# A window-attention layer on one core: the score projection as four 64-row, 64-column products side by side instead of one block-diagonal product

## The chip, the cores and the metric

The kernel runs on one core of one Trainium2 chip. The metric is the device time of one execution in microseconds (us), over three runs of the same kernel. A core has five engines that run their own instruction streams and meet through semaphores: TensorE (PE in the profile, its weight loads PEld), VectorE (DVE), ScalarE (ACT), GpSimd (POOL) and SyncE (SP), which here starts the loads. TensorE writes to PSUM, which has eight banks of 128 partitions by 512 fp32 columns.

## The reference, cut to what matters

Input `x` is 8 images of 64 channels, 256 by 256, all fp32. The first layer, for each image:

```
qk = conv1x1(x, qk_w, qk_b); q, k = split(qk);  v = conv1x1(x, v_w, v_b)
attn = softmax(einsum('ntc,nsc->nts', windows(q), windows(k)) * SCALE)     # 8x8 windows: 64 tokens, 64 channels
attn_out = conv1x1(from_windows(attn @ windows(v)), out_w, out_b) * gate   # gate: from the mean of x over the image
ms  = conv1x1(relu(conv3x3(x, ms1_w)), ms2_w)
x1  = x + attn_out + ms
out = x1 + fc2(gelu(fc1(layernorm_over_channels(x1))))
```

The second layer takes a Hartley transform of that output, keeps 20 by 20 modes, mixes channels per mode, transforms back and blurs. The change touches only the first layer.

## The kernel before, in words

**Tiling.** The 8 images are four pairs. The 64 channels of the first image of a pair lie on partitions 0 to 63, those of the second on 64 to 127. A pair is worked through in 32 strips of 8 rows by 256 columns, so a strip has 32 windows of 8 by 8 pixels; 128 strips in all. `xt` holds the strip as loaded, `xw` the same pixels in window order, in four quarters of 8 windows (512 pixels).

**Work of a strip.** The query and key projections are folded into one 64 by 64 matrix: `g = g_w^T xw + g_b`, and the scores of a window are `g^T xw`. `g_w` is that matrix twice on the diagonal of a 128 by 128 array with zeros elsewhere, so one product of 128 rows by 512 pixels does a quarter for both images. In the order of TensorE's stream, the pieces are called in this text as follows.

- V0, V1 (`project_values`): values of windows 0 to 15 and 16 to 31, 32 small products each.
- G0 to G3 (`project_scores`): the projection of one quarter each.
- S0, S1 (`scores`): the scores of 16 windows each, 32 products of 64 by 64.
- Z (`components`): the first transform of the strip two before, 8 products of 512 columns that run in pairs.
- C (`convolve`): the 3x3 convolution, 9 taps of 8 products on tiles of 64 rows by 32 columns.
- F0, F1 (`feed_forward`): fc1 of the strip before. P0, P1 (`transpose_probs`): transposes of the softmax. H (`convolved`): ms2. A (`attended`): attention times values, added to H.
- T0, T1 (`token_major`): transposes of the left and right half of `x1`.

TensorE's order in a strip before: V0, G2, G3, S0, Z, S1, V1, C (2 taps), F0, C (1), F1, C (6), P0, P1, H, A, then G0 of the next strip, T0, G1 of the next strip, T1.

**The other engines.** ScalarE evacuates PSUM: `scores_in` moves a G from its bank to `g` and adds the bias `g_b`, `values` moves V, `token_major` moves T, `columns` moves Z, `transposed` moves P, `relu` makes `hid` from C; `gelu`, `exponentials` and `gap_sum` read SBUF. VectorE, in order: `moments(1)`, `maxima(0)` and `shifted(0)` (which read S0), `variance(1)`, `maxima(1)`, `shifted(1)`, `denominators`, `scaled(0)`, `scaled(1)` (which read F0 and F1 and make the input of gelu), `residual(0)`, `residual(1)` (which read A and make `x1`), `moments(0)`, `variance(0)`. GpSimd takes the power for the layer norm, multiplies the softmax by its reciprocal sum and makes the next `xw`.

**What sets the order.** Each engine's order is written out by hand in its own `strip` function; semaphores named after the step tell when a bank or a buffer may be used (`g_ok[j]`: ScalarE has emptied G j; `s_sub[q]`: VectorE has read S q for the last time; `x1_ok[q]`: residual q is done; `h2_ok`: scaled is done). The tables `B_G`, `B_V`, ... say which of the eight banks each step uses; a step that takes a bank over waits for whoever empties it. Strips run in hardware loops of 6 (first and last pair) or 8 (the pairs between) strips written out. Going round such a loop happens 14 times, and between pairs `turn` computes the gate, 3 times after the first.

Of the kernel before, what the change touches and what calls it, by code (L numbers as in the profile page):

```python
# [29 lines left out]
ALU = mybir.AluOpType  # L30
# [20 lines left out]
CH = 4  # L51
# [62 lines left out]
def conv_layer_then_hartley_kernel(nc, t, out):  # L114
# [6 lines left out]
    with top:  # L121
# [30 lines left out]
def prepare(nc, t, x_pair, keep):  # L152

    with ExitStack() as ctx:
# [101 lines left out]
        def _(v):  # L256
# [7 lines left out]

            for tile in (fc2_w, same_w, g_w):
                v.memset(tile[:], 0.0)
# [5 lines left out]
            v.wait_ge(pe, 1)  # L272
            for a in range(2):
                s = slice(a * C, a * C + C)
                v.tensor_scalar(g_w[s, s], pA[s, 0:C], SCALE, None, ALU.mult)
            v.tensor_scalar(g_b[:], pA[:, 2 * C:2 * C + 1], SCALE, None, ALU.mult)
# [32 lines left out]
def main(nc, t, x_pair, comps, keep):  # L309

    with ExitStack() as ctx:
# [61 lines left out]
        B_T = ((6, 7), (2, 3))  # L373

        consts_in, zero_row, half_set = sem("consts_in"), sem("zero_row"), sem("half_set")
# [4 lines left out]
        xw_ok = sems("xw_ok", CH)  # L380
        g_ps, g_ok = sems("g_ps", CH), sems("g_ok", CH)
        v_ps, v_ok = sems("v_ps", 2), sems("v_ok", 2)
# [163 lines left out]
        def _(sc):  # L546
            def scores_in(j, n1):
                sc.wait_ge(g_ps[j], n1)
                sc.activation(g[:, 8 * j:8 * j + 8].rearrange("c k w -> c (k w)"), bank[B_G[j]][:],  # L549
                              ACT.Identity, bias=g_b[:]).then_inc(g_ok[j], 1)  # L550

# [53 lines left out]
            def strip(n1, par, s, following, since=2, until=2):  # L605
                c2, c1, c0, cn = counts(sc, n1)
                if since >= 2:
                    gelu(1, c2)
                scores_in(2, c0)
                scores_in(3, c0)  # L610
                values(0, c0)
                if since >= 2:
                    columns(0, c2)
                exponentials(0, c0)
                if since >= 2:
                    columns(1, c2)
                values(1, c0)
                if since >= 2:
                    store(c2)
                exponentials(1, c0)  # L620
                if following is not None:
                    gap_sum(s, c0)
                relu(c0)
                transposed(0, c0)
                transposed(1, c0)
                if since >= 1:
                    gelu(0, c1)
                token_major(0, par, c0)
                if until >= 2:
                    scores_in(0, cn)  # L630
                token_major(1, par, c0)
                if until >= 2:
                    scores_in(1, cn)

            def turn(pair, n):

                sc.wait_ge(gate_pe, pair * 3 + 1)
                for a in range(2):
                    last = sc.activation(hidden[:, a:a + 1], bank[4 + a][0:SE, 0:1], ACT.Relu, bias=se1_b[:],
                                         scale=1.0 / (H * W))  # L640
                last.then_inc(gate_act, 1)
                sc.wait_ge(gate_pe, pair * 3 + 2)
                sc.activation(gate[:], bank[5][:, 16:18], ACT.Sigmoid, bias=se2_b[:]).then_inc(gate_act, 1)

            def drain(n1):
                gelu(1, n1 - 2)
                columns(0, n1 - 2)
# [15 lines left out]
        def _(v):  # L663
# [82 lines left out]
            def turn(pair, n):  # L746
# [13 lines left out]
                for a in range(2):  # L760
                    s = slice(a * C, a * C + C)
                    last = v.tensor_tensor(val_w[s, :], bank[4][s, a * C:a * C + C], vw_plain[s, :], ALU.mult)
                last.then_inc(pair_w, 1)
# [12 lines left out]
        def _(p):  # L776
# [24 lines left out]
            def scores(q, n1):  # L801

                for j in (2 * q, 2 * q + 1):
                    p.wait_ge(g_ok[j], n1)
# [88 lines left out]
            def strip(n1, par, s, following, since=2, until=2):  # L893
                c2, c1, c0, cn = counts(p, n1)
                if since >= 1:
                    p.wait_ge(x1_ok[1], c1)
                project_values(0, c0)
                if since >= 1:
                    p.wait_ge(t_ok[0][0], c1)
                project_scores(2, c0)  # L900
                if since >= 1:
                    p.wait_ge(t_ok[0][1], c1)
                project_scores(3, c0)
                scores(0, c0)
                if since >= 1:
                    for a in range(2):
                        p.wait_ge(t_ok[1][a], c1)
                if since >= 2:
                    for q in range(2):
                        p.wait_ge(f_ok[q], c2)  # L910
                    components(0, par)
                    components(1, par)
                scores(1, c0)
                p.wait_ge(v_ok[0], c0)
# [9 lines left out]
                if since >= 1:  # L924
                    feed_forward(0)
                convolve(taps_order[2:3], par)
                p.wait_ge(v_ok[1], c0)
                if since >= 1:
                    feed_forward(1)
                convolve(taps_order[3:9], par).then_inc(c_ps, 1)  # L930
                for a in range(2):
                    p.wait_ge(s_sub[1][a], c0)
                transpose_probs(0, c0)
                p.wait_ge(h_ok, c0)
                transpose_probs(1, c0)
                if since >= 1:
                    p.wait_ge(h2_ok[0], c1)
                    p.wait_ge(h2_ok[1], c1)
                convolved(0)
# [3 lines left out]
                if until >= 2:  # L943
                    project_scores(0, cn)
                token_major(0, c0)
                if until >= 2:
                    project_scores(1, cn)
                token_major(1, c0)

            def turn(pair, n):  # L950

                if not isinstance(n, int) or n > 0:
                    p.wait_ge(x1_ok[1], n)
                p.wait_ge(gate_dve, pair * 3 + 1)
                p.sem_inc(ready, 1)
                for a in range(2):
                    s = slice(a * C, a * C + C)
                    last = mm(bank[4 + a][0:SE, 0:1], se1_t[s, :], gap[s, :])
                last.then_inc(gate_pe, 1)
                p.wait_ge(gate_act, pair * 2 + 1)  # L960
                mm(bank[5][:, 16:18], se2_t[:].rearrange("o a c -> o (a c)"), hidden[:]).then_inc(gate_pe, 1)
                p.wait_ge(gate_dve, pair * 3 + 2)
                p.sem_inc(ready, 1)
                for a in range(2):
                    last = mm(bank[4][:, a * C:a * C + C], gate_wide[:, a, :], ident[0:C, 0:C])
                last.then_inc(gate_pe, 1)
# [446 lines left out]
```

## Time and profile before

| | before |
|---|---|
| time, median of 3 runs | 4834.49 us (4827.79 to 4836.44) |
| the profiled execution: its own time | 4838.45 us |
| its span, first to last instruction | 4836.6 us |
| TensorE busy | 4342.4 us (90%) |
| VectorE busy | 3108.9 us (64%) |
| ScalarE busy | 2741.4 us (57%) |
| GpSimd busy | 1580.4 us (33%) |
| mean granted TensorE clock | 0.963 |

The strips fill the span from about 110 us to 4150 us; ahead of them stand the weight preparation and the first gate, behind them the mixing of modes and the way back. Consecutive matmuls overlap in the records, so the length of a block of work is best read from its start to the start of the next block, and the time from a block's start to the end of its last record is what a waiting engine sees.

### The profile page before, as it was taken

How to read it: one execution, taken by the hardware profiler on the slowest of the kernel's cores; microseconds unless marked ns; L12 is line 12 of the kernel's file. 1: busy time of each engine (PE TensorE's matmuls, PEld its weight loads, DVE VectorE, ACT ScalarE, POOL GpSimd, SP SyncE). 2: the span in 40 equal slices, each digit the busy share in tenths (PEclk: the TensorE clock that was granted, in tenths of full speed). 3: DMA queues.
4: the chain of work that ended last, by engine and by line, in shares of the span. 5: the costliest groups of instructions: out<-in, count | busy, mean ns of one | idle time of the engine just before them, and what ended most of it. 6: DMA issues, size and time to landing. Idle time of an engine off the chain costs nothing. (4 is left out here: it accounts for less than half of the span.)

```text
span 4836.6 us, 224558 instructions
## 1 busy us (share of the span) xinstructions
PE 4342.4 (90%) x98530; PEld 2602.7 (54%) x98530; DVE 3108.9 (64%) x12792; ACT 2741.4 (57%) x4580; POOL 1580.4 (33%) x1335
## 2 busy tenths in 40 slices
PE   0899999999999999989999999999999999457998
PEld 0555555555555555555555555555555555226766
DVE  0576776777767676767676767777777777226433
ACT  4566666666666566656566656656566555102444
POOL 2333333333333333434333333333333434000000
PEclk9999999999999999999999999999999999666999
DMA  8222222222222222222222222211111111673999
GB/s 282 98 92 90 92 92 82 85 91 92 92 90 92 73 92 92 92 78 94 83 92 90 94 90 76 89 58 58 58 58 58 58 55 50 204 268 99 340 340 336
DMA packets 286095, 549.54 MB, mean 114 GB/s; under 512 B 14864, under 2 KB 229296, under 8 KB 270448
## 3 DMA queue, kind: packets, MB, share of 16 engines
q1 hardware_dynamic: 198608, 480.00, 28.3%
q10 hardware_dynamic: 84768, 55.06, 4.6%
q8 instruction: 778, 12.75, 1.1%
q0 software_dynamic: 1792, 0.52, 0.2%
q14 instruction: 149, 1.22, 0.1%
HBM read 358.30 MB, written 176.16 MB: 111 GB/s over the span
## 5 line engine op out<-in xcount | busy, mean ns | idle before, releaser
L504 POOL TENSOR_TENSOR rstd<-vare,minus_half 128x16 f32<-128x16 f32 x256 | 742.3, 2900 | 2145.0 <-DVE vare L703 2145.0
L778 PE MATMUL bank<-xt,conv_w 64*32 64x512 f32 (+1 forms) x18432 | 1112.5, 594 | 4.3 <-issue 3.2
L712 DVE SCALAR_TENSOR_TENSOR act_h<-bank,rstd,ffn_b 128x64 f32<-128x64 f32 x4096 | 797.5, 274 | 7.3 <-PE bank L778 5.8
L721 DVE SCALAR_TENSOR_TENSOR x<-bank,x_b,xt 128x512 f32<-128x512 f32 x512 | 350.7, 744 | 659.5 <-PE bank L778 659.5
L571 ACT ACTIVATE hid<-bank,conv_b 128x512 f32<-128x512 f32 x256 | 161.9, 684 | 919.5 <-PE bank L778 919.5
L690 DVE BATCH_NORM_STATS2 stats<-x1t 128x6 f32<-128x64 f32 x4096 | 543.9, 211 | 185.1 <-ACT x1t L584 106.3
L508 POOL TENSOR_TENSOR prob<-prob,rden 128x512 f32<-128x512 f32 x512 | 517.9, 1043 | 316.3 <-DVE rden L683 316.3
L778 PEld LDWEIGHTS bank<-xt,conv_w 64*32 64x32 f32 x18432 | 380.6, 105 | 414.5 <-issue 375.7
L778 PE MATMUL bank<-xw,g_w 128*128 128x512 f32 x1024 | 550.3, 641 | 22.9 <-POOL xw L512 17.5
L667 DVE TENSOR_REDUCE mx<-bank 128x8 f32<-128x512 f32 x512 | 329.6, 685 | 267.6 <-PE bank L778 267.4
L778 PE MATMUL bank<-x1t,colb 128*64 128x512 f32 x1024 | 470.8, 603 | 6.7 <-ACT act_h L589 6.7
L778 PE MATMUL bank<-act_h,colb 128*64 128x512 f32 x1024 | 471.0, 603 | 0.0
L584 ACT ACTIVATE x1t<-bank 128x512 f32<-128x512 f32 x512 | 277.9, 595 | 236.0 <-PE bank L887 226.8
L549 ACT ACTIVATE g<-bank,g_b 128x512 f32<-128x512 f32 x512 | 342.0, 695 | 115.9 <-PE bank L778 115.9
L778 PEld LDWEIGHTS bank<-ffn_w,x 64*64 64x64 f32 x16384 | 271.5, 134 | 233.2 <-issue 231.8
L778 PEld LDWEIGHTS bank<-xw,g 64*64 64x64 f32 x16384 | 266.2, 135 | 215.5 <-issue 215.3
L778 PE MATMUL bank<-val_w,xw 64*64 64x64 f32 x16384 | 308.7, 224 | 78.9 <-issue 75.8
L778 PEld LDWEIGHTS bank<-val_w,xw 64*64 64x64 f32 x16384 | 278.4, 138 | 102.7 <-issue 102.3
L673 DVE TENSOR_TENSOR prob<-bank,mx 128x512 f32<-128x512 f32 x512 | 326.8, 679 | 0.0
L856 PE MATMUL bank<-ident,prob 128*128 128x128 f32 x2048 | 279.8, 280 | 49.8 <-ACT hid L571 49.8
L778 PE MATMUL bank<-ffn_w,x 64*64 64x64 f32 x16384 | 312.5, 222 | 13.1 <-issue 12.1
L856 PEld LDWEIGHTS bank<-ident,prob 128*128 128x128 f32 x2048 | 219.4, 141 | 188.6 <-issue 108.6
(142 smaller groups left out, 6205.8 us busy)
## 6 DMA issues: line engine op xcount, KB each, us to landing
xt<-in_x SPq DMA_DIRECT2D x240, 640.0 KB, 5.0
out<-stage SPq DMA_DIRECT2D x256, 512.0 KB, 8.0
xg<-in_x SPq DMA_DIRECT2D x96, 1024.0 KB, 8.3
mode_columns<-zs ACTq DMA_DIRECT2D x256, 160.0 KB
work<-mode_columns SPq DMA_DIRECT2D x40, 1024.0 KB, 10.8
xs<-in_x SPq DMA_DIRECT2D x8, 4096.0 KB, 20.2
w<-in_w ACTq DMA_DIRECT2D x2, 6400.0 KB, 54.3
xt<-in_x SPq DMA_DIRECT2D x8, 1152.0 KB, 5.5
```

The lines of the kernel that those rows point to most:

```text
L504: pool.tensor_tensor(rstd[:, q], vare[:, q], minus_half[:], ALU.pow).then_inc(rstd_ok[q], 1)
L508: pool.tensor_tensor(prob[:, q, a], prob[:, q, a], rden[:, q, a].unsqueeze(2).to_broadcast([128, 8, 64]), ALU.mult).then_inc(s_nrm[q][a], 1)
L549: sc.activation(g[:, 8 * j:8 * j + 8].rearrange("c k w -> c (k w)"), bank[B_G[j]][:], ACT.Identity, bias=g_b[:]).then_inc(g_ok[j], 1)
L571: last = sc.activation(hid[:, a], bank[B_C[a]][:], ACT.Relu, bias=conv_b[:])
L584: sc.activation(x1t[par][:, q, 4 * k:4 * k + 4].rearrange("w h c -> w (h c)"), bank[B_T[q][k]][:], ACT.Identity).then_inc(t_ok[q][k], 1)
L667: v.tensor_reduce(mx[:, q, a], bank[B_S[q][a]][:].rearrange("w (k s) -> w k s", k=8), AX_X, ALU.max)\
L673: v.tensor_tensor(prob[:, q, a], bank[B_S[q][a]][:].rearrange("w (k s) -> w k s", k=8), mx[:, q, a].unsqueeze(2).to_broadcast([128, 8, 64] ...
L690: last = v.bn_stats(stats[:, q, h, a, :], x1t[par][:, q, h, a * C:a * C + C])
L712: last = v.scalar_tensor_tensor(out=act_h[:, q, h, a * C:a * C + C], in0=bank[B_F[q][a]][:, h * C:h * C + C], scalar=rstd[:, q, h, a:a + 1 ...
L721: last = v.scalar_tensor_tensor(out=x1[:, :, at], in0=bank[B_A[q][k]][:].rearrange("c (h w) -> c h w", h=WS), scalar=x1_b[:], in1=xt[par][ ...
L778: return p.matmul(o, l, r, start=start, stop=stop, skip_group_check=True)
L856: last = p.transpose(bank[B_P[q][a]][:, 128 * m:128 * m + 128], prob[:, q, a, 2 * m:2 * m + 2, :].rearrange("w k s -> w (k s)"), ident[:])
```

## The change

The score projection no longer uses a 128 by 128 block-diagonal matrix. `g_w` is now 128 by 64, the same 64 by 64 matrix once for each image. `project_scores(j)` for j = 0, 1 issues four products of 64 rows, 64 columns and 512 pixels, one to each quadrant of the array: row half a is the image, column half b a quarter of the windows, k = j + 2 (a xor b). The two row halves write different banks. So a call covers two quarters of both images, and there are two calls per strip where there were four. The results of the second column half lie on partitions of the other image, so `scores_in` sorts them back with four activations of 64 partitions each, where it had one of 128 for a quarter.

Both calls now stand at the end of the strip before, and banks and order follow: V0 takes banks 0 and 1 from G0, S1 takes 4 and 5 from G1. TensorE's new order is V0, Z, S0, S1, V1, C (2), F0, C (2), F1, C (5), P0, P1, H, A, G0, T0, T1, G1. On ScalarE the second gelu moves from the start of the next strip to stand beside the first, and the two `columns` stand together. VectorE's and GpSimd's order stay.

```diff
@@ prepare / keep
-        g_w = keep_sb("g_w", [128, 128])
+        g_w = keep_sb("g_w", [128, C])
@@ main
-        B_G = (0, 1, 6, 7)
-        B_V = ((4, 5), (4, 5))
-        B_S = ((0, 1), (6, 7))
+        B_G = ((0, 1), (4, 5))
+        B_V = ((0, 1), (0, 1))
+        B_S = ((6, 7), (4, 5))
         B_Z = (2, 3)
-        B_C = (0, 1)
+        B_C = (6, 7)
         B_F = ((2, 3), (4, 5))
-        B_P = ((6, 7), (0, 1))
+        B_P = ((0, 1), (6, 7))
@@ scalar: scores_in
-                sc.activation(g[:, 8 * j:8 * j + 8].rearrange("c k w -> c (k w)"), bank[B_G[j]][:],
-                              ACT.Identity, bias=g_b[:]).then_inc(g_ok[j], 1)
+                for a in range(2):
+                    for b in range(2):
+                        k = j + 2 * (a ^ b)
+                        last = sc.activation(g[a * C:a * C + C, 8 * k:8 * k + 8].rearrange("c k w -> c (k w)"),
+                                             bank[B_G[j][a]][b * C:b * C + C, :], ACT.Identity,
+                                             bias=g_b[b * C:b * C + C])
+                last.then_inc(g_ok[j], 1)
@@ tensor: project_scores
-                p.wait_ge(xw_ok[j], n1)
-                mm(bank[B_G[j]][:], g_w[:], xw[:, 8 * j:8 * j + 8].rearrange("c k w -> c (k w)")).then_inc(g_ps[j], 1)
+                for k in (j, j + 2):
+                    p.wait_ge(xw_ok[k], n1)
+                p.sem_inc(ready, 1)
+                for b in range(2):
+                    for a in range(2):
+                        k, c, o = j + 2 * (a ^ b), slice(a * C, a * C + C), slice(b * C, b * C + C)
+                        last = mm(bank[B_G[j][a]][o, :], g_w[c, :],
+                                  xw[c, 8 * k:8 * k + 8].rearrange("c k w -> c (k w)"))
+                last.then_inc(g_ps[j], 1)
@@ tensor: strip
-                if since >= 1:
-                    p.wait_ge(x1_ok[1], c1)
+                p.wait_ge(g_ok[0], c0)
                 project_values(0, c0)
...
-                project_scores(2, c0)
...
-                project_scores(3, c0)
-                scores(0, c0)
...
                     components(0, par)
                     components(1, par)
+                if since >= 1:
+                    for k in range(2):
+                        p.wait_ge(t_ok[0][k], c1)
+                scores(0, c0)
                 scores(1, c0)
...
                     project_scores(0, cn)
                 token_major(0, c0)
+                token_major(1, c0)
                 if until >= 2:
                     project_scores(1, cn)
-                token_major(1, c0)
```

On TensorE, at the seam between two strips (`probT,val` is A, `xw,g_w` is G, `ident,x` is T, `val_w,xw` is V, `xw,g` is S, `colb` is Z), before:

```order
L778 MATMUL bank<-probT,val 64x8x8 x64
L778 MATMUL bank<-xw,g_w 128x512
L887 MATMUL bank<-ident,x 128x128 x8
L778 MATMUL bank<-xw,g_w 128x512
L887 MATMUL bank<-ident,x 128x128 x8
L778 MATMUL bank<-val_w,xw 64x64 x32
L778 MATMUL bank<-xw,g_w 128x512 x2
L778 MATMUL bank<-xw,g 64x64 x32
L778 MATMUL bank<-x1t,colb 64x512
L778 MATMUL bank<-act_h,colb 64x512
```

And after the change, the same seam:

```order
L777 MATMUL bank<-probT,val 64x8x8 x64
L777 MATMUL bank<-xw,g_w 64x512 x4
L893 MATMUL bank<-ident,x 128x128 x16
L777 MATMUL bank<-xw,g_w 64x512 x4
L777 MATMUL bank<-val_w,xw 64x64 x32
L777 MATMUL bank<-x1t,colb 64x512
L777 MATMUL bank<-act_h,colb 64x512
```

The four single G products became two groups of four, both ahead of V0; T0 and T1 stand together, and S0 stands behind Z, beside S1.

On ScalarE, the same seam before (`x1t<-bank` evacuates T, `g<-bank` evacuates G, `act_h<-act_h` is gelu, `val<-bank` evacuates V):

```order
L589 ACTIVATE act_h<-act_h 128x1024
L584 ACTIVATE x1t<-bank 128x512 x2
L549 ACTIVATE g<-bank,g_b 128x512
L584 ACTIVATE x1t<-bank 128x512 x2
L549 ACTIVATE g<-bank,g_b 128x512
L589 ACTIVATE act_h<-act_h 128x1024
L549 ACTIVATE g<-bank,g_b 128x512 x2
L555 ACTIVATE val<-bank 128x512 x2
L595 ACTIVATE zs<-bank 128x512
```

And after it:

```order
L593 ACTIVATE act_h<-act_h 128x1024 x2
L588 ACTIVATE x1t<-bank 128x512 x2
L551 ACTIVATE g<-bank,g_b 64x512 x4
L588 ACTIVATE x1t<-bank 128x512 x2
L551 ACTIVATE g<-bank,g_b 64x512 x4
L559 ACTIVATE val<-bank 128x512 x2
L599 ACTIVATE zs<-bank 128x512 x2
```

Four activations of `g` per strip became eight of half the partitions; the second gelu went ahead of the T evacuations.

## Rows read from the trace of the kernel before

**Rows 1.** The page, section 1: busy time of each engine.

```profile
PE 4342.4 (90%) x98530; PEld 2602.7 (54%) x98530; DVE 3108.9 (64%) x12792; ACT 2741.4 (57%) x4580; POOL 1580.4 (33%) x1335
```

**Rows 2.** Timeline of TensorE, one strip: start, us, line, what, [idle before].

```profile
2001.07 2.10 PE L778 MATMUL bank<-probT,val 64*64 64x64 f32 x128
2003.10 1.13 PE L778 MATMUL bank<-xw,g_w 128*128 128x512 f32 x2
2004.06 1.04 PE L887 MATMUL bank<-ident,x 128*128 128x128 f32 x8
...
2005.80 1.04 PE L887 MATMUL bank<-ident,x 128*128 128x128 f32 x8
2006.76 1.16 PE L778 MATMUL bank<-val_w,xw 64*64 64x64 f32 x64
2007.85 1.98 PE L778 MATMUL bank<-xw,g_w 128*128 128x512 f32 x4
2009.77 1.16 PE L778 MATMUL bank<-xw,g 64*64 64x64 f32 x64
2010.86 0.64 PE L778 MATMUL bank<-x1t,colb 128*64 128x512 f32 x1
...
2014.44 1.16 PE L778 MATMUL bank<-xw,g 64*64 64x64 f32 x64
2015.42 1.11 PE L778 MATMUL bank<-val_w,xw 64*64 64x64 f32 x60
...
2017.17 1.95 PE L778 MATMUL bank<-xt,conv_w 64*32 64x512 f32 x32
...
2030.12 1.11 PE L778 MATMUL bank<-hid,ms_w 32*64 32x512 f32 x16
2031.17 2.10 PE L778 MATMUL bank<-probT,val 64*64 64x64 f32 x128
```

**Rows 3.** Timeline of TensorE: H of the first and of the last strip.

```profile
158.46 1.11 PE L778 MATMUL bank<-hid,ms_w 32*64 32x512 f32 x16
...
4121.13 1.11 PE L778 MATMUL bank<-hid,ms_w 32*64 32x512 f32 x16
```

**Rows 4.** Timeline of ScalarE in the strip of rows 2.

```profile
2005.13 1.08 ACT L584 ACTIVATE x1t<-bank 128x512 f32<-128x512 f32 x2 [1.54 <-PE bank L887]
2006.10 0.69 ACT L549 ACTIVATE g<-bank,g_b 128x512 f32<-128x512 f32 x1
...
2009.35 1.28 ACT L549 ACTIVATE g<-bank,g_b 128x512 f32<-128x512 f32 x2
2010.49 1.11 ACT L555 ACTIVATE val<-bank 128x512 f32<-128x512 f32 x2
```

**Rows 5.** Timeline of VectorE in the strip of rows 2.

```profile
2002.30 2.73 DVE L721 SCALAR_TENSOR_TENSOR x<-bank,x_b,xt 128x512 f32<-128x512 f32 x4 [4.58 <-PE bank L778]
...
2011.00 1.29 DVE L667 TENSOR_REDUCE mx<-bank 128x8 f32<-128x512 f32 x2 [0.18 <-PE bank L778]
2012.20 1.28 DVE L673 TENSOR_TENSOR prob<-bank,mx 128x512 f32<-128x512 f32 x2
...
2014.00 0.17 DVE L703 TENSOR_TENSOR vare<-dsq,msum 128x16 f32<-128x16 f32 x1
...
2018.07 1.27 DVE L680 TENSOR_REDUCE den<-prob 128x8 f32<-128x512 f32 x2
...
2020.97 6.23 DVE L712 SCALAR_TENSOR_TENSOR act_h<-bank,rstd,ffn_b 128x64 f32<-128x64 f32 x32
```

**Rows 6.** Groups by line and shape: an activation of 64 partitions; columns: busy us, mean ns.

```profile
L1150 ACT ACTIVATE work<-tb 64x80 f32<-64x80 f32 x40 | 9.6, 239 | 246.6 <-PE tb L1202 246.4
```

**Rows 7.** Timeline of TensorE: pauses with no releaser, in a strip at 385 us and at a loop's end.

```profile
385.11 0.39 PE L778 MATMUL bank<-xw,g 64*64 64x64 f32 x10 [1.59 <-issue]
...
565.00 1.16 PE L778 MATMUL bank<-val_w,xw 64*64 64x64 f32 x64 [2.56 <-issue]
566.09 3.62 PE L778 MATMUL bank<-xw,g_w 128*128 128x512 f32 x4
```

More of the change, by code:

```diff
@@ L263, in link @@
                 v.wait_ge(dve, steps[0])
-            for tile in (fc2_w, same_w, g_w):
+            for tile in (fc2_w, same_w):
                 v.memset(tile[:], 0.0)
@@ L272, in _ @@
             v.wait_ge(pe, 1)
-            for a in range(2):
-                s = slice(a * C, a * C + C)
-                v.tensor_scalar(g_w[s, s], pA[s, 0:C], SCALE, None, ALU.mult)
+            v.tensor_scalar(g_w[:], pA[:, 0:C], SCALE, None, ALU.mult)
             v.tensor_scalar(g_b[:], pA[:, 2 * C:2 * C + 1], SCALE, None, ALU.mult)
@@ L627, in strip @@
                     gelu(0, c1)
+                    gelu(1, c1)
                 token_major(0, par, c0)
@@ L638, in turn @@
                 for a in range(2):
-                    last = sc.activation(hidden[:, a:a + 1], bank[4 + a][0:SE, 0:1], ACT.Relu, bias=se1_b[:],
+                    last = sc.activation(hidden[:, a:a + 1], bank[B_GATE[a]][0:SE, 0:1], ACT.Relu, bias=se1_b[:],
                                          scale=1.0 / (H * W))
@@ L642, in turn @@
                 sc.wait_ge(gate_pe, pair * 3 + 2)
-                sc.activation(gate[:], bank[5][:, 16:18], ACT.Sigmoid, bias=se2_b[:]).then_inc(gate_act, 1)
+                sc.activation(gate[:], bank[B_GATE[1]][:, 16:18], ACT.Sigmoid, bias=se2_b[:]).then_inc(gate_act, 1)
             def drain(n1):
-                gelu(1, n1 - 2)
                 columns(0, n1 - 2)
@@ L801, in scores @@
             def scores(q, n1):
-                for j in (2 * q, 2 * q + 1):
+                for j in range(2):
                     p.wait_ge(g_ok[j], n1)
@@ L912, in strip @@
                     components(1, par)
+                if since >= 1:
+                    for k in range(2):
+                        p.wait_ge(t_ok[0][k], c1)
+                scores(0, c0)
                 scores(1, c0)
@@ L925, in strip @@
                     feed_forward(0)
-                convolve(taps_order[2:3], par)
-                p.wait_ge(v_ok[1], c0)
[L928 to L932, printed above, removed]
+                convolve(taps_order[2:4], par)
+                if since >= 1:
+                    for a in range(2):
+                        p.wait_ge(s_sub[1][a], c0)
+                    feed_forward(1)
+                convolve(taps_order[4:9], par).then_inc(c_ps, 1)
+                p.wait_ge(v_ok[1], c0)
                 transpose_probs(0, c0)
@@ L936, in strip @@
                 if since >= 1:
-                    p.wait_ge(h2_ok[0], c1)
-                    p.wait_ge(h2_ok[1], c1)
+                    for q in range(2):
+                        p.wait_ge(h2_ok[q], c1)
+                else:
+                    for a in range(2):
+                        p.wait_ge(s_sub[1][a], c0)
                 convolved(0)
@@ L945, in strip @@
                 token_major(0, c0)
+                token_major(1, c0)
                 if until >= 2:
                     project_scores(1, cn)
-                token_major(1, c0)
             def turn(pair, n):
                 if not isinstance(n, int) or n > 0:
-                    p.wait_ge(x1_ok[1], n)
+                    for k in range(2):
+                        p.wait_ge(t_ok[1][k], n)
                 p.wait_ge(gate_dve, pair * 3 + 1)
@@ L957, in turn @@
                     s = slice(a * C, a * C + C)
-                    last = mm(bank[4 + a][0:SE, 0:1], se1_t[s, :], gap[s, :])
+                    last = mm(bank[B_GATE[a]][0:SE, 0:1], se1_t[s, :], gap[s, :])
                 last.then_inc(gate_pe, 1)
                 p.wait_ge(gate_act, pair * 2 + 1)
-                mm(bank[5][:, 16:18], se2_t[:].rearrange("o a c -> o (a c)"), hidden[:]).then_inc(gate_pe, 1)
+                mm(bank[B_GATE[1]][:, 16:18], se2_t[:].rearrange("o a c -> o (a c)"), hidden[:]).then_inc(gate_pe, 1)
                 p.wait_ge(gate_dve, pair * 3 + 2)
```

23 lines of the change are left out of this document (7 added, 16 removed).

## The prediction

> **What bounds the kernel now.** I read the page's busy times first: TensorE is busy for 90% of the span and no other engine for more than 64% [rows 1], so the question is whether TensorE is also the engine that is waited for. The timeline of one strip answers it: from A at 2001.07 to A at 2031.17 the blocks follow each other without a wait for another engine, but for a short one in front of P1; the strip takes 30.10 us [rows 2]. In that strip V1 lasts from 2015.42 to 2017.17, 1.75 us, where V0 with the same 64 records lasts 1.09 (2006.76 to 2007.85): 0.66 us of it is a pause that no engine causes. I call a strip without such a pause quiet: 30.10 - 0.66 = 29.44 us. H of the first strip starts at 158.46 and H of the 128th at 4121.13 [rows 3], so the mean is 3962.7 / 127 = 31.20 us. The 1.76 us more per strip, 224 us in all, are pauses of TensorE's own instruction stream and what follows from them. They are largest where a loop goes round: 2.56 us with no releaser ahead of V0 at 565.00 [rows 7]. So TensorE's chain bounds the kernel. The other engines have to be read for slack only: VectorE had just 0.18 us of idle time before S0's maxima at 2011.00, and 4.58 before the residual [rows 5].
>
> **What TensorE saves.** A block is taken from its start to the next start [rows 2]. G0 takes 0.96, G2 with G3 1.92 (2007.85 to 2009.77), so the four cost about 3.8 us a strip. A new group of four products of 512 columns should take what a pair of such products side by side takes in Z: 3.58 us (2010.86 to 2014.44) for 8 products in 4 pairs, 0.90 for a pair. The eight tiles of a convolution tap show that more than two such products run together: two taps are 1.95 us to the end of the last record, 16 products. I take 0.90 for a group; the bounds are 0.86, a little under it, and 0.96, G0's slot now. That is 1.8 us a strip instead of 3.8: 2.0 us saved, 250 us over 128 strips, if nothing else came to bind. It does, in two places.
>
> **First place: V0 waits for ScalarE.** V0 now writes the banks of G0, and ScalarE empties G0 only after T0. Counted from the end of A (the start of G0, 2003.10):
> - G0 ends at 0.90 and T0 starts; it needs the first half of the residual, which starts at 2002.30 and takes half of 2.73 [rows 5], so it is there at 0.6.
> - T0's last record ends 1.04 after its start [rows 2], ScalarE starts 0.03 later (2005.13 against 2005.10) and takes 0.97 for the pair (2005.13 to 2006.10) [rows 4]: 2.94.
> - Four activations for `g`. Back to back a bias activation takes a new one every 0.57 us (2009.35 to 2010.49 is 1.14 for two) and a single one is 0.69 long [rows 4], so the fourth ends 3 x 0.57 + 0.69 = 2.40 later: 5.34. With 0.05 for the semaphore V0 starts at 5.4.
>
> Now V0 starts at 2006.76, which is 3.66 after the same point [rows 2]. V0 comes 1.74 us later than before, although TensorE's own work there (two groups, two transposes of 0.96 at most) ends at 3.7.
>
> What an activation of 64 partitions and 512 columns costs, this trace does not show; the one with 64 partitions has 80 columns and takes 239 ns [rows 6], about 0.15 us fixed and 1 ns a column, the same that 128 partitions of 512 columns give (0.69 with a bias). Half the partitions therefore save nothing, and I take 0.57. The nearest rows bound it at 0.485 (the T pair without a bias, 0.97 for two) and 0.69 (no overlap at all) [rows 4]: -0.34 to +0.48 us a strip, -37 to +53 us over 110 strips.
>
> The page "TensorEngine Tiling (Array Packing)" of the Trainium skill speaks against this change in its section on the PSUM bottleneck: tiling speeds up TensorE but not the evacuation of PSUM, and the copy may become the bottleneck. The trace agrees as far as it goes: the price of an evacuation is set by its columns.
>
> **Second place: the convolution waits for VectorE.** It takes the banks of S0 over, and S0 has moved behind Z. Counted from V0's start:
> - V0 1.09, Z 3.58, so S0 starts at 4.67. The maxima start 1.23 after S0 (2009.77 to 2011.00), and VectorE's last read of S0 ends 2.48 after that (2011.00 to 2013.48) [rows 2, 5]. With 0.05 the convolution starts at 8.43. TensorE would be there at 4.67 + 1.09 + 0.98 + 1.09 = 7.83, so it waits 0.6.
> - Before: 2006.76 to 2017.17 is 10.41, quiet 9.75 [rows 2].
>
> This stretch is 1.32 us shorter than before. The two G that left it are 1.92, the rest is the wait.
>
> **Rest of the strip.** From the convolution to A 14.00 us (2017.17 to 2031.17) stay, with the same products in another order [rows 2]. VectorE sits closer under it: its chain from S0's maxima (V0 + 5.90) runs 2.48, then 0.7 of variance (2013.48 to 2014.17), 2.4 for S1, and from the denominators to the end of scaled 9.13 (2018.07 to 2027.20) [rows 5]. That ends 20.6 after V0; H, which waits for it, stands at 8.43 + 12.95 = 21.4 (2017.17 to 2030.12). Cover is left, 0.8 us, so nothing is added. The moved gelu fits into the 1.54 us that ScalarE idles before T0 [rows 4]. The zeroing of `g_w` and the setup are under 1 us.
>
> **The sum.** An ordinary strip: +1.74 - 1.32 = +0.42 us. There are 17 strips at whose end a loop goes round or a pair changes (14 and 3, from the code). There V0 is late by the pause anyway, 2.56 us at 565.00 against a new wait of 1.7 [rows 7], and ScalarE's work is hidden under it; only the -1.32 stays. Pauses in V1, such as the 0.66 in the strip shown, fall into the 0.6 that the convolution waits; I take 6 us for them, an estimate. So 110 x 0.42 = +46, 17 x -1.32 = -22, -6: +18 us. On the profiled execution's own 4838.5 that is 4856.5; it lies 4 above the median of the runs, so I forecast 4853 us.
>
> **The rivals.**
> - *The pauses shrink.* 224 us of pauses now stand in a stream that never stops for others. TensorE would stop 2.3 us in every strip, and if its instructions come in ahead during that time, or a pause falls just where it would wait, a part goes away. For it: they are large, and S0, where a pause of 1.59 stood [rows 7], comes later. Against: dense blocks (S0, S1, V1) now follow directly on each other, and the pauses sit in dense blocks. Without the 17 pauses of 2.56 at loop ends there are 180 us; a third of them is 60: 4793 us. If the activations are also at their lower bound, 4756. This is the way in which the kernel gets faster.
> - *The clock falls at the new wait.* After the pause of 2.56 us the four records of G2 and G3 took 3.62 us instead of 1.98 [rows 7]: half the clock, 1.2 instead of 2.4 GHz, and about 1.7 us lost. A pause of 1.59 us at 385.11 had no such sequel: its ten records took 0.39, the full-clock pace of Z's and S's records elsewhere. The new wait of 1.7 lies just above the pause that did nothing. Should the clock fall in a quarter of the 110 strips, that is 28 x 1.7 = +47: 4900 us; from all of them +187: 5040. It is decided by whether Z behind the new wait runs at half pace.
> - *Four tiles do not run together.* If they go as two pairs, G0 takes 1.8 us and delays T0 by 0.9 in each strip: +115, 4968 us. Z's pairs and the convolution's eight tiles speak against it.
> - *The change does what it says on TensorE.* If V0's wait were absent (ScalarE fast enough), each strip would gain the 1.3 us of the second place, 127 x 1.3 = 165 us, and the time would be about 4670. ScalarE's rows leave no room for it.
>
> **How the numbers follow.** Within 0.2% (10 us around 4834.5) a measurement of this kernel can't tell a change. The forecast with its own bounds (4816 to 4906 by the activation) has 0.51, shrinking pauses 0.33, the clock 0.10, the pairs 0.03, the full gain 0.03. Of the first, 0.11 falls within 0.2% and 0.01 under it; of the shrinking pauses, 0.04 stay within. So faster 0.01 + 0.29 + 0.03 = 0.33, the same 0.15, slower 0.39 + 0.13 = 0.52. The range has to take in the pauses at 4793 and the clock in a quarter of the strips at 4900, with a little beyond each: 4778 to 4912.
>
> **What would show it.** A wait of 1.6 to 1.8 us in front of V0 put down to ScalarE's line for `g`, one of 0.6 in front of the first tap put down to VectorE's subtraction, G groups of 0.9 us, eight 64x512 activations with starts 0.57 apart, and quiet strips of 29.8 us. The forecast is wrong if the mean pause per strip falls below 1.3 us, if the granted clock of the main stage falls under 0.98, or if VectorE's `scaled` ends after P1, which would put a wait in front of H.

## The result and the profile after

The changed kernel takes 5045.93 us in the median of 4 runs (5043.35 to 5058.16) against 4834.19 before: the ratio is 1.0445, 95% interval 1.0426 to 1.0465. The forecast was 4853, and the range ended at 4912. The side was right, the size was not: +212 us, not +19, and that lies outside the range.

The page after, first the busy times, then the granted clock in 40 slices:

```profile
PE 4204.2 (83%) x99554; PEld 2472.1 (49%) x99554; DVE 3102.7 (62%) x12790; ACT 3137.8 (62%) x5079; POOL 1582.3 (31%) x1335
...
PEclk9999999999999999999999999999999999866999
```

TensorE's busy time fell by 138 us and the span grew [rows 1]; ScalarE has 396 us more. Who waits for whom (engine, line waited at, releaser: us in total, times, longest), after:

```profile
PE bank L777 <- ACT g L551: 209.7, 113, 2.9
...
PE bank L777 <- issue: 178.2, 204, 5.2
```

The first row did not exist before: TensorE waits for ScalarE's evacuation of G. The second counts gaps for which the profile shows no releaser, called pauses in this text. One strip on TensorE, after (start, us, line, what, [idle before]):

```profile
2034.67 2.10 PE L777 MATMUL bank<-probT,val 64*64 64x64 f32 x128
2036.58 1.05 PE L777 MATMUL bank<-xw,g_w 64*64 64x512 f32 x8
2037.56 2.21 PE L893 MATMUL bank<-ident,x 128*128 128x128 f32 x16
2039.70 1.09 PE L777 MATMUL bank<-xw,g_w 64*64 64x512 f32 x8
2042.57 1.16 PE L777 MATMUL bank<-val_w,xw 64*64 64x64 f32 x64 [1.77 <-ACT g L551]
2043.88 0.61 PE L777 MATMUL bank<-x1t,colb 128*64 128x512 f32 x1 [0.15 <-issue]
...
2047.46 0.79 PE L777 MATMUL bank<-xw,g 64*64 64x64 f32 x35
```

A to V0 takes 7.90 us (2034.67 to 2042.57) where it took 5.69 [rows 2]. And ScalarE beside it, after:

```profile
2038.69 1.09 ACT L588 ACTIVATE x1t<-bank 128x512 f32<-128x512 f32 x2 [0.56 <-PE bank L893]
2039.66 2.76 ACT L551 ACTIVATE g<-bank,g_b 64x512 f32<-64x512 f32 x4
2042.45 1.08 ACT L588 ACTIVATE x1t<-bank 128x512 f32<-128x512 f32 x2
2043.56 2.77 ACT L551 ACTIVATE g<-bank,g_b 64x512 f32<-64x512 f32 x4
```

Four activations of 64 partitions take 2.79 us (2039.66 to 2042.45), 0.695 from start to start, where two of 128 partitions took 0.57 each [rows 4]. They do not overlap at all: each starts some 0.01 us after the one before has ended.

The second place, in the strip before: S0, V1 and the convolution on TensorE, then the reads of S0 on VectorE, after:

```profile
2016.59 2.10 PE L777 MATMUL bank<-xw,g 64*64 64x64 f32 x128
2018.51 1.27 PE L777 MATMUL bank<-val_w,xw 64*64 64x64 f32 x64
2020.66 1.95 PE L777 MATMUL bank<-xt,conv_w 64*32 64x512 f32 x32 [0.89 <-DVE prob L672]
...
2017.82 1.29 DVE L666 TENSOR_REDUCE mx<-bank 128x8 f32<-128x512 f32 x2 [5.19 <-PE bank L777]
2019.03 1.28 DVE L672 TENSOR_TENSOR prob<-bank,mx 128x512 f32<-128x512 f32 x2
```

VectorE is through with S0 at 2020.31, 3.72 us after S0's start, as forecast [rows 5]; TensorE starts the convolution 0.35 us later still, where 0.05 was forecast.

H of the first strip starts at 160.47 and of the 128th at 4328.59, a mean of 32.82 us a strip against 31.20 [rows 3]. 127 x 1.62 = 206 us, so the whole loss lies in the strips (from the last H to the end it is 716.1 against 715.5 us). Taken from block to block, each at its median over the strips, a quiet strip takes 30.87 us, against the 29.44 of the strip before (29.41 by the same medians). So +1.43 us, 182 of the 206 us, are work and regular waits; pauses and clock grew by 0.19 us a strip, 24 us. Time at half clock between the first and last H, summed over the clock's own records, is 191 us against 113.

### The profile page after: what moved, and what is told of

It is laid out like the page before. It is cut to its first block and busy times, and to the rows that moved or that the text cites. A ratio compares the mean times of both kernels' runs of the same rounds, so it can differ in the third digit from the quotient of the medians.

```text
span 5044.7 us, 227374 instructions
## 1 busy us (share of the span) xinstructions
PE 4204.2 (83%) x99554; PEld 2472.1 (49%) x99554; DVE 3102.7 (62%) x12790; ACT 3137.8 (62%) x5079; POOL 1582.3 (31%) x1335
## 3 DMA queue, kind: packets, MB, share of 16 engines
q8 instruction: 781, 12.80, 1.1%
## 5 line engine op out<-in xcount | busy, mean ns | idle before, releaser
L551 ACT ACTIVATE g<-bank,g_b 64x512 f32<-64x512 f32 x1024 | 698.0, 682 | 31.0 <-PE bank L777 18.2
L777 PE MATMUL bank<-val_w,xw 64*64 64x64 f32 x16384 | 332.5, 228 | 324.5 <-ACT g L551 206.8
L777 PEld LDWEIGHTS bank<-xt,conv_w 64*32 64x32 f32 x18432 | 354.5, 105 | 500.3 <-issue 475.6
L777 PE MATMUL bank<-x1t,colb 128*64 128x512 f32 x1024 | 523.6, 658 | 17.2 <-issue 9.0
L777 PE MATMUL bank<-act_h,colb 128*64 128x512 f32 x1024 | 525.0, 660 | 0.0
L777 PEld LDWEIGHTS bank<-val_w,xw 64*64 64x64 f32 x16384 | 297.7, 141 | 438.5 <-issue 437.0
L565 ACT ACTIVATE prob<-prob 128x512 f32<-128x512 f32 x512 | 313.2, 630 | 180.8 <-DVE prob L672 179.6
L559 ACT ACTIVATE val<-bank 128x512 f32<-128x512 f32 x512 | 277.9, 594 | 88.2 <-PE bank L777 44.4
```

The source lines that it names most:

```text
L551: last = sc.activation(g[a * C:a * C + C, 8 * k:8 * k + 8].rearrange("c k w -> c (k w)"), bank[B_G[j][a]][b * C:b * C + C, :], ACT.Identit ...
L559: last = sc.activation(val[:, q, a].rearrange("s w c -> s (w c)"), bank[B_V[q][a]][:], ACT.Identity)
L565: sc.activation(prob[:, q, a], prob[:, q, a], ACT.Exp).then_inc(s_exp[q][a], 1)
L777: return p.matmul(o, l, r, start=start, stop=stop, skip_group_check=True)
```

## The experiments

All times are compared with the kernel before on the same chip; its median there was 4815 to 4837 us, so ratios are the measure. The changed kernel itself is at 1.0445. The expectations count from 5046 and 4835 us; to compare, a ratio has to be taken times 4834.

**Half of the evacuation left out.** After the first strip, `scores_in` does only b = 0, so half of `g` stays stale.

```diff
-                    for b in range(2):
+                    for b in range(2 if isinstance(n1, int) and n1 == 1 else 1):
```

> The changed kernel, with two of the four activations of each G evacuation left out after the first strip (half of g is then stale). Theory 1, the evacuation is the price: in the changed kernel the four activations start 0.695 us apart, not 0.57, and V0 waits about 1.9 us for them. With two of them gone V0 comes 1.39 us earlier in each strip and the wait in front of V0 falls to about 0.5 us: 5046 - 128 x 1.39 = 4868 us, and if the extra half-clock time (191 us against 113) goes with the long waits, up to 39 us less, 4830. Theory 2, pauses of the instruction stream and the clock carry the 211 us and ScalarE's wait only covers them: the time stays above 4960. Theory 3, the wait in front of the convolution decides alone: it stays at 5046.

Measured: 4876.7 us, ratio 1.0128 (1.0111 to 1.0145). The wait fell to a quarter and G1 to V0 from 2.86 to 1.47 us:

```profile
PE bank L777 <- ACT g L551: 48.5, 111, 1.3
```

That is 1.39 x 127 = 177 us of work predicted, about 150 measured by the ratio; half-clock time fell to 99 us. So leaving out two of the four activations of a call takes away about 70% of the loss, half-clock time included. Part of what they free goes to pauses: S0 with S1 takes 2.42 us in the median, where the changed kernel has 1.95. Here both activations of a call read the same 64 partitions, and they still start 0.685 us apart (0.672 long).

**The new order with the old products.** The 128-row block-diagonal `g_w`, two products per G call, two activations of 128 partitions.

```diff
-                for b in range(2):
-                    for a in range(2):
-                        k, c, o = j + 2 * (a ^ b), slice(a * C, a * C + C), slice(b * C, b * C + C)
-                        last = mm(bank[B_G[j][a]][o, :], g_w[c, :], ...)
+                for a in range(2):
+                    k = j + 2 * a
+                    last = mm(bank[B_G[j][a]][:], g_w[:], xw[:, 8 * k:8 * k + 8].rearrange("c k w -> c (k w)"))
```

> The new order and banks, but the old products: each G call is two block-diagonal products of 128 rows, and the evacuation two activations of 128 partitions. Theory 1 (evacuation): TensorE pays 1.8 us in place of 0.98 for each G, but ScalarE needs 1.27 in place of 2.78 for each, so V0 waits for nothing and starts about 5.6 us after A instead of 5.98; the stretch behind it is unchanged. 5046 - 128 x 0.4 = 4995, and down to 4960 with a clock that falls less. So the new order alone is slower than before by 130 to 160 us, and the tiles on top of it add 50 to 90. Rival, the order is harmless and the tiles with their evacuation are the whole loss: 4835 to 4860.

Measured: 4954.21 us, ratio 1.0288 (1.0271 to 1.0305). Order and banks alone cost 2.9%, the tiles with their evacuation in that order another 1.5%. Two activations of 128 partitions start 0.57 us apart here too. Here nothing waits for ScalarE's `g`; what is left is the second place of the prediction:

```profile
PE bank L777 <- DVE prob L672: 56.2, 69, 1.5
```

V1 to the convolution takes 2.16 us in the median, for 1.09 us of work, and A to V0 7.4 us, since both G calls now stand in it.

**Register waits ahead.** `f_ok`, T0's `t_ok` and `x_in` are waited for in front of V0, not behind the late semaphores.

```diff
+                p.wait_ge(x_in[par], loaded(p, c0, par))
+                ...f_ok[q], c2 and t_ok[0][k], c1 ...
                 p.wait_ge(g_ok[0], c0)
                 project_values(0, c0)
```

> The changed kernel with three waits of TensorE that are long satisfied (f_ok, t_ok of T0, x_in, whose values come from registers computed there) moved ahead of the wait in front of V0, so that nothing but the late semaphore stands in front of Z and of the convolution. Theory: TensorE starts 0.36 us after the late semaphore in both places, where it starts 0.05 after one in front of P1 and 0.14 in front of V0, because it works through these waits only after the late one; two times 0.25 us a strip: 5046 - 64 = 4982. Rival, 0.3 us is what any wait that TensorE meets asleep costs here: no change, 5046 within 10.

Measured: 5054.42 us, ratio 1.0494 (1.0476 to 1.0511): no gain, rather 0.5% worse. Both places got shorter (V0 to Z 1.09 from 1.31, V1 to the convolution 1.90 from 2.15), but G1 to V0 grew from 2.86 to 3.18, and half-clock time from 191 to 253 us. From VectorE's last read of S0 to the convolution it is now 0.10 us in the median instead of 0.36, as the theory says; but from ScalarE's last activation of G0 to V0 it is 0.47 instead of 0.15, with the same waits standing ahead of the late one. So the delay moved and did not go away, and what makes it up is not shown.

**Z first.** G0 makes quarters 0 and 1, ScalarE evacuates T0, T1, G0, G1, and TensorE runs Z, S0, V0, S1, V1. The three register waits of the version above stand ahead here too, S0 waits for G0 alone, and the second exponentials stand ahead of the second `values`.

```diff
-                        k = j + 2 * (a ^ b)
+                        k = 2 * j + (a ^ b)
...
-                project_values(0, c0)
...
                     components(1, par)
                 scores(0, c0)
+                project_values(0, c0)
                 scores(1, c0)
```

> A version meant to keep the tiles and lose the waits: G0 makes the quarters 0 and 1 (k = 2j + (a xor b)), so S0 needs G0 alone; ScalarE evacuates T0, T1, then G0, G1; TensorE's order is G0, T0, T1, G1, Z, S0, V0, S1, V1. From A's end: T1 is evacuated at about 4.3, Z 4.4 to 8.0, G0's evacuation 4.2 to 7.0 lies under it, S0 8.0, V0 9.1, S1 10.2 (G1 evacuated at 9.8), V1 11.2, and VectorE is through with S0 at 8.0 + 3.7 + 0.1 = 11.8: the convolution starts at 12.3 against 14.9 in the changed kernel and 13.4 in the kernel before. Theory 1 (waits at the seam are the loss): 1.1 us a strip less than before, 4835 - 140 = 4695 us, with pauses as before. Rival, pauses in the instruction stream grow when the small products stand close together: 4760 to 4850.

Measured: 4976.61 us, ratio 1.0342 (1.0321 to 1.0364), far from the expected gain, and above the rival's range too. The two regular waits are nearly gone, and pauses took their place:

```profile
PE bank L776 <- issue: 331.4, 277, 5.4
...
PE bank L776 <- ACT x1t L588: 30.1, 110, 1.2
```

331 us of gaps without a releaser, where the same view of the kernel before has 122:

```profile
PE bank L778 <- issue: 122.4, 96, 5.3
```

V1 takes 2.02 us in the median and 1.04 at best.

**Which form of activation stands alone.** In G0 the activations keep their partitions, in G1 they cross without a bias, so `g` is not the one wanted.

```diff
+                        if j == 0:
+                            last = sc.activation(g[b * C:b * C + C, ...], bank[...][b * C:b * C + C, :], ACT.Identity, bias=...)
+                        else:
+                            last = sc.activation(g[a * C:a * C + C, ...], bank[...][b * C:b * C + C, :], ACT.Identity)
```

> The changed kernel with two other forms of the evacuation, so that g is not the one that is wanted: in G0 the four activations keep their partitions (0 to 63 stay on 0 to 63, 64 to 127 on 64 to 127), in G1 they cross as before but have no bias. If the crossing from one partition half to the other makes each activation stand alone (0.695 us from start to start against 0.57 for two of 128 partitions), G0's starts fall to 0.57 and G1's stay near 0.60 (0.695 less the 0.1 that a bias adds to the T evacuations' 0.595). If it is the 64 partitions themselves, both stay serial: 0.69 in G0, 0.60 in G1, with no overlap. If it is the bias that has to be fetched anew for each, G1 falls to about 0.49 and G0 stays.

Measured, in a single run: 5023.87 us. What counts here are the rows of ScalarE:

```profile
2000.04 2.76 ACT L552 ACTIVATE g<-bank,g_b 64x512 f32<-64x512 f32 x4
2003.79 2.39 ACT L556 ACTIVATE g<-bank 64x512 f32<-64x512 f32 x4
```

From start to start 0.694 us in G0 (the activation itself 0.682) and 0.600 in G1 (0.591). Neither the crossing nor the bias is the cause: an activation of 64 partitions by 512 columns starts only when the one before has ended, where those of 128 partitions start 0.1 us before that.

**The wait filled.** Eight products into banks 6 and 7, which nobody reads, in front of V0.

> The changed kernel with eight more products (two groups of four, 64x64x512, about 1.8 us) written into banks 6 and 7, which nobody reads, in the time in which TensorE waits in front of V0. Theory, the clock: the long wait in front of V0 brings the granted clock down in the stretch behind it (191 us at half clock between the first and the last strip against 113 before); with the wait filled, half-clock time falls to 110 to 130 us and the time by 30 to 40 us, to 5006 to 5016, although TensorE does more work. Rival, the half-clock stretches come from the pauses of the instruction stream alone: nothing changes in them and 8 x 4 more instructions per strip make the pauses longer: 5046 to 5070.

Measured: 5112.26 us, ratio 1.0599 (1.0576 to 1.0623). Half-clock time fell only to 154 us, and gaps without a releaser grew to 275 us. From G1 to V0 it is 2.86 us as before, but S0 with S1 takes 2.67 us in the median instead of 1.95. The theory that the filled wait would win 30 to 40 us fell, and the loss is larger than the rival's range; what the clock costs by itself stays open, for the filler also lengthened the instruction stream and moved pauses.

**VectorE takes half of G0's evacuation.**

```diff
+            def scores_in(n1):
+                v.wait_ge(g_ps[0], n1)
+                for a in range(2):
+                    s = slice(a * C, a * C + C)
+                    last = v.tensor_scalar(g[s, 0:8]..., bank[B_G[0][a]][s, :], g_b[s], None, ALU.add)
+                last.then_inc(g_okv, 1)
```

> The changed kernel with two of G0's four evacuations given to VectorE, between its residuals and moments(0), where it idles about 2 us; ScalarE keeps the two that cross partitions. V0 can start 1.39 us earlier as in the run that left half of them out, but TensorE's G1 is only through 3.9 us after G0's start, so 4.6 against 5.98: -1.39 us a strip, 5046 - 176 = 4870 us; G1's evacuation stays 2.78 and is hidden under Z. Rival: VectorE's 1.3 us more in that place delay moments and maxima, and the wait in front of the convolution takes the gain back: above 4950.

Measured: 4878.38 us, ratio 1.0131 (1.0110 to 1.0153), the same as with half left out. From G1 to V0 it is 1.58 us. So 3.1 of the 4.45% were ScalarE's time at that place, with the half-clock time that hangs on it (89 us are left), and a kernel that computes all of `g` gets them back. The other 1.3% stay, and pauses took part of the gain again: S0 with S1 takes 2.56 us, and gaps without a releaser are 278 us against 178.

**Dense blocks apart.** The split evacuation and Z first, but TensorE runs Z0, S0, Z1, V0, S1, C (2 taps), V1, C (1), F0, C (1), F1, C (5). The register waits stand ahead, and on ScalarE the two `columns` go ahead of the first `values`.

> The version with Z first, changed so that no two dense blocks of small products stand together: TensorE's order is G0, T0, T1, G1, Z0, S0, Z1, V0, S1, C (2 taps), V1, C (1), F0, C (1), F1, C (5), and G0's evacuation is split between ScalarE and VectorE. Theory, pauses of the instruction stream follow dense runs of small products: in the run with Z first, V1 took 2.10 us in the median where the fastest took 1.04, with no engine waited for, and the strips lost 3 us each to pauses. Apart, they lose 1.8 as before; quiet strips should take about 28.2 us: 127 x (28.2 + 1.8) against 127 x 31.2 is -150, 4685 us. Rival: the pauses are set by the number of instructions per time and come back elsewhere, whatever the order: 4780 to 4830.

Measured: 4887.70 us, ratio 1.0155 (1.0133 to 1.0178). Block by block a quiet strip takes 28.5 us, the mean is 31.55: the pauses were 3 us a strip. The rival held in kind, though 4888 is above its range. One of the pauses, in S1:

```profile
2017.15 0.28 PE L790 MATMUL bank<-xw,g 64*64 64x64 f32 x2
2019.01 1.16 PE L790 MATMUL bank<-xw,g 64*64 64x64 f32 x62 [1.58 <-issue]
```

But the last pair, which loads no `xg`, had 30.27 us a strip where the middle ones had 31.4 and 31.7. That led to the next three.

**The two loads exchanged,** in the changed kernel, in the kernel before and in the version with dense blocks apart:

```diff
-                        load(pair, s, done, (1 + j) % 2)
                         gap_piece(sp.snap(pair + 1), sp.snap(s - 1), done)
+                        load(pair, s, done, (1 + j) % 2)
```

SyncE's queue in the changed kernel, where the 0.64 MB of `xt` and the 1 MB of `xg` are issued together at the seam:

```profile
2005.02 0.33 SPq L452 DMA_DIRECT2D xt<-in_x  x1
2005.64 0.33 SPq L455 DMA_DIRECT2D xt<-in_x  x1
2006.30 0.33 SPq L463 DMA_DIRECT2D xg<-in_x  x1
```

and with the exchange, where `xg` goes out in the convolution:

```profile
2010.23 0.33 SPq L452 DMA_DIRECT2D xt<-in_x  x1
2010.82 0.33 SPq L455 DMA_DIRECT2D xt<-in_x  x1
2028.40 0.33 SPq L463 DMA_DIRECT2D xg<-in_x  x1
```

> The changed kernel with SyncE's two loads of a strip exchanged: the 1 MB for the next pair's channel means (xg) is issued as soon as the sum before it is done, in the convolution, and not together with the 0.64 MB of xt after the residual. Theory, supply under load: TensorE's own instructions are fetched through the same DMA engines, in 16 KB pieces, and come late while 1.6 MB are loaded at the seam of two strips; in the last pair, which has no xg load, the strips' mean is 32.19 us against 32.78 in the middle pairs. Loads apart: 96 strips x 0.5, -30 to -50 us: 5000 to 5016. Rival, the pauses have nothing to do with the loads, the last pair is faster because ScalarE has no sum there: 5046 within 10.

> The kernel before with the same exchange of the two loads. Its middle pairs take 31.31 us a strip and the last 30.46. Supply under load: 96 x 0.4 to 0.8 = -40 to -75 us, 4745 to 4780 against 4817 on this chip. Rival: 4817 within 10. If the load in the convolution only moves the pauses there: 4810 to 4840.

> The version with dense blocks apart and the same exchange. It is the shortest on TensorE when quiet (28.5 us a strip) and has the most pauses, 3.1 us a strip; its middle pairs take 31.5 us and its last pair 30.27. Supply under load: 96 x 1.2 = -115 us, 4888 - 115 = 4773, faster than before. Rival, pauses grow to whatever TensorE leaves free: no change within 20 us, 4870 to 4900.

Measured: 5006.07 us, ratio 1.0352 (1.0335 to 1.0369); 4821.94, ratio 0.9968 (0.9954 to 0.9982); 4765.01, ratio 0.9843 (0.9825 to 0.9861). The middle pairs fell from 32.78 to about 32.15 us a strip in the changed kernel and from about 31.55 to 30.15 in the version with dense blocks apart; in the kernel before only from 31.3 to 31.1, less than expected: 15 us in all, between theory and rival. The last pair, which has no `xg` to move, stayed where it was in all three: 32.18 and 32.29, 30.46 and 30.54, 30.25 and 30.28 us a strip. Gaps without a releaser in the third went from

```profile
PE bank L790 <- issue: 220.4, 204, 5.5
```

to

```profile
PE bank L790 <- issue: 136.7, 141, 5.2
```

So part of the pauses goes away when the loads are apart, and most where TensorE's quiet strip is the shortest (28.5 us). This version beats the kernel before by 1.6%, which is small but clear of the noise; against the kernel before with the same exchange it is 1.25%.

**What the pauses end with.** The trace keeps the packets of every DMA queue. One queue brings instructions, in packets of 16 KB; this is its line for the changed kernel (packets, MB, share):

```profile
q8 instruction: 781, 12.80, 1.1%
```

Its 12.80 MB over 99,554 matmuls and as many weight loads are 64 bytes each, so it is taken to be TensorE's. Between the first and the last H the changed kernel has 79 pauses of 0.8 us and more. 77 of them end 1.15 to 1.9 us after a packet of this queue has landed, 1.43 in the median; of all matmuls only 14% start that long after one. In the kernel before it is 37 of 43 pauses, in the version with Z first 154 of 171, with dense blocks apart 74 of 91. So most long pauses end with the arrival of instructions. They are fewer with the loads apart (35 of 51), but the packets themselves did not get shorter by it (1.00 us each in the median with the loads together, 1.04 apart), so how the loads delay them is not shown.

**The same version with block-diagonal products,** evacuated by ScalarE alone.

> The fast version (dense blocks apart, loads exchanged) with the old block-diagonal products in place of the tiles, each G two products of 128 rows, and ScalarE alone evacuating with two activations of 128 partitions for a call. It tells what the tiles are worth where no wait hides them. Theory, TensorE's time decides here: two times 0.85 us more of G, of which 0.3 us falls into what Z waits for T1's evacuation: +1.4 us in a quiet strip, less some 0.3 of pauses that the slower stream loses; 127 x 1.1 = +140, 4765 + 140 = 4905. Rival, the order and the loads made the gain and the tiles give next to nothing, since what they free is eaten by pauses and by the wait for the evacuation: 4765 to 4810.

Measured: 4781.53 us, ratio 0.9938 (0.9917 to 0.9959). By the ratios the tiles, with VectorE's share of the evacuation, are worth 0.95% there, 46 us; the times themselves, from two chips, differ by 16. Either is far under the 140 expected. Block by block a quiet strip takes 1.0 us more, but the means of the profiled executions are 30.74 and 30.62 us: the slower stream has 65 us of gaps without a releaser in place of 137 and 31 us at half clock in place of 89.

## Why the prediction was wrong, step by step

**What bounds the kernel: right.** TensorE's chain, with little slack elsewhere.

**TensorE's saving: right.** A group of four tiles takes 0.97 us (2036.58 to 2037.56), forecast 0.90 with 0.96 as the upper bound. The pair rival is out. T0 and T1 take 2.14 us where 1.92 at most was assumed; V0 does not wait for that.

**First place: right in kind, too small.** V0 was to start 5.4 us after G0 and starts 5.99 after it (2036.58 to 2042.57). The first failed step is the activation: I took 0.57 us from start to start from two 128-partition activations, and reasoned that partitions do not matter. They do: 0.695, the upper bound I had named. That is 0.37 of the 0.59 us. T0's evacuation starts 2.11 us after G0 instead of 1.97, and V0 starts 0.15 us after ScalarE's last activation (2042.42 to 2042.57) instead of 0.05.

The Trainium skill says on its page "TensorEngine Tiling (Array Packing)", section PSUM Bottleneck, that tiling speeds up TensorE but not the evacuation of PSUM. The trace agrees, with more force than I used: split by partitions, the evacuation costs 2.79 us in place of 1.14 for the same data.

**The second failed step: what TensorE needs behind a late semaphore.** I had 0.05 us everywhere, which is what it takes in front of P1. It is 0.15 in front of V0 and 0.35 in front of Z and of the convolution. I had no wait at all in front of Z. But Z takes T1's banks over, and T1's evacuation stands behind G0's on ScalarE; it ends at 2043.53, Z starts at 2043.88 (the row with 0.15 idle), and V0's slot grew from 1.09 to 1.31. In the second place VectorE's reads take as long as forecast, and the convolution comes 0.30 us later than forecast by the start-up alone. From V0 to the convolution that makes 8.96 us instead of 8.43.

**Rest of the strip: right.** 14.01 us from the convolution to A, forecast 14.00, and no wait in front of H.

**The sum.** Quiet: forecast +0.42 us, measured +1.43: +0.48 from A to V0, +0.53 behind it. The 1.01 us between them are the activations (0.37), the start-ups behind late semaphores (0.10 + 0.22 + 0.30 = 0.62) and T0's later evacuation (0.14), less 0.12 by which A got shorter (1.91 us after, 2.03 before). Over 127 strips that is 128 of the 188 us that the strips' sum was off (206 against 18). So the start-ups, which I had taken as nearly nothing, weigh more (79 us) than the activation that I had bounded (47 us).

The other 60 us are loop ends, pauses and clock. Against 127 ordinary strips (53 us) they were to give 35 us back, and they took 24. The half-clock time rose by 78 us, which at half speed is up to 39 us of TensorE's work. The clock rival was therefore partly true: 45 stretches at half clock in place of 15, nearly the quarter of the strips that I priced at 47 us and gave a chance of 0.10. Of the signs that I named for a wrong forecast, this one was seen: the granted clock is 0.98 in the first half of the strips and 0.97 in the second (150 to 2150 and 2150 to 4100 us), where the kernel before has 0.98 and 0.99. One of the 45 stretches, after:

```profile
2010.00 1.16 PE L777 MATMUL bank<-val_w,xw 64*64 64x64 f32 x64 [2.02 <-ACT g L551]
2011.31 0.81 PE L777 MATMUL bank<-x1t,colb 128*64 128x512 f32 x1 [0.15 <-issue]
2011.91 1.06 PE L777 MATMUL bank<-x1t,colb 128*64 128x512 f32 x1
...
2016.03 0.59 PE L777 MATMUL bank<-x1t,colb 128*64 128x512 f32 x1
```

Behind a wait of 2.02 us the record of a Z product takes 1.06 us, at the end of Z again 0.59. The wait is longer than the 1.59 that did nothing [rows 7], since ScalarE was slower than I took it. It does not always bring the clock down: half the clock is granted at some time in V0 or the Z behind it in 18 of 27 strips with a wait of 2.02 us, and in 8 of 78 with one of 1.77 to 1.79.

**Shrinking pauses: wrong.** The mean is 1.95 us a strip after (32.82 - 30.87) against 1.76 before, clock included; where the stream got shorter, in the versions with Z first, they grew.

## What to carry to other kernels

When a product is split into tiles whose results have to be sorted by partition, price the evacuation first: here the number of instructions doubled and their overlap went. Look at what stands behind it in that engine's queue as well as at who waits for it. And in a stream of many small products read the gaps without a releaser against the loads and against the packets that bring instructions: here they were 2.5% of the time before, 3.5% after the change and 6.7% with Z first, and time that a reordering freed went in part to them.

## What was not expected of the hardware

- An activation of 64 partitions by 512 columns does not overlap with the next: 0.694 us from start to start with a bias (0.682 long), 0.600 without (0.591 long), crossing partitions or not, and 0.685 where both read the same 64; 128 partitions: 0.57 with a bias at 0.695 long.
- TensorE starts 0.05 us after a late semaphore in front of P1, 0.15 in front of V0 and 0.35 in front of Z and of the convolution, where waits on register values stand behind the late one. With these waits moved ahead it is 0.10 in front of the convolution and 0.47 in front of V0, so the register waits alone do not explain it.
- Two loads of 0.64 and 1 MB issued together cost TensorE up to 1.4 us a strip more than issued apart, in gaps that no engine causes, and only in the pairs that have the 1 MB load.
- Most of TensorE's long pauses end about 1.4 us after a 16 KB packet of the instruction queue has landed (77 of 79 after, 37 of 43 before).
- Not settled: what a stretch at half clock costs here by itself, how the loads lengthen the pauses, and what the pauses end with that follow no such packet (15 of 25 in the version with block-diagonal products).
